# Recommender tower on one core: Gram products of tile 2 ahead of the layers of tile 1, and another split of the last strips

**Profiler page.** The page is one execution under the profiler, slowest core; times in us unless marked ns, Lnnn a source line. Parts: engine busy times, 40 slices in busy tenths (PEclk is TensorE's granted clock), DMA queues, the critical chain, the costliest instruction groups (busy, mean ns, idle before and its releaser), DMA issues.

```text
span 132.9 us, 1860 instructions
## 1 busy us (share of the span) xinstructions
PE 106.4 (80%) x674; PEld 92.5 (70%) x674; DVE 64.7 (49%) x110; ACT 67.6 (51%) x129; POOL 76.8 (58%) x87
## 2 busy tenths in 40 slices
PE   0699999989988799999998998873399675703991
PEld 0385686666857599999897997762399675603991
DVE  5599999577959336776225325233004304220020
ACT  5399798799897245869626534333010413320101
POOL 2788778777778778778778778777772000040000
PEclk9999999999999999999999999999558999655579
DMA  3997466255893122123223122123221000001000
GB/s 71 303 256 179 75 201 184 69 182 125 231 369 110 46 53 64 46 65 97 58 74 100 39 64 58 41 62 83 71 59 39 5 0 0 0 13 47 0 0 1
DMA packets 5690, 11.76 MB, mean 88 GB/s; under 512 B 2582, under 2 KB 3050, under 8 KB 5682
## 3 DMA queue, kind: packets, MB, share of 16 engines
q1 hardware_dynamic: 3080, 6.52, 16.1%
q0 software_dynamic: 2528, 5.07, 15.7%
q10 hardware_dynamic: 74, 0.07, 0.2%
HBM read 10.86 MB, written 0.00 MB: 82 GB/s over the span
## 4 chain that ended last, share of the span: by engine, by line
PE 66%; SPq 10%; DMA 8%; ACT 5%; issue 4%; DVE 3%; ACTq 2%
PE ps_gram L310 23%; PE ps_gram L365 15%; PE ps_h_bank L392 12%; SPq L237 9%; DMA dots<-sums_even 3%; DMA dense<-in_r_dense_features 3%; PE ps_h_bank L403 3%; ACT sums_even L703 3%; PE ps_act L344 2%; PE ps_dve L344 2%; PE ps_gram L301 2%; ACTq L723 2%; PE ps_h_bank L378 2%; DMA dots<-table 2%; DVE table L565 2%
## 5 line engine op out<-in xcount | busy, mean ns | idle before, releaser
L282 POOL DMA_INDIRECT rows<-in_cold,cold_rows x76 | 74.3, 977 | 25.0 <-issue 22.2
L365 PE MATMUL ps_gram<-vecs 128*128 128x108 f32 x256 | 32.5, 281 | 5.7 <-DVE vecs L515 2.8
L365 PEld LDWEIGHTS ps_gram<-vecs 128*128 128x128 f32 x256 | 30.6, 196 | 7.3 <-ACT vecs L644 2.9
L310 PE MATMUL ps_gram<-one_hot,table_hi 125*128 125x512 f32 x58 | 23.8, 430 | 1.8 <-issue 1.8
L392 PE MATMUL ps_h_bank<-dots,w_dots 128*128 128x128 f32 x96 | 16.6, 351 | 10.1 <-DMA dots<-table 5.4
L527 DVE TENSOR_TENSOR one_hot<-ps_gram,row_id 125x1024 fp32r<-125x1024 f32 (+1 forms) x22 | 23.0, 1095 | 0.8 <-PE ps_h_bank L301 0.8
L392 PEld LDWEIGHTS ps_h_bank<-dots,w_dots 128*128 128x128 f32 x96 | 15.9, 261 | 10.7 <-DMA dots<-table 5.6
L310 PE MATMUL ps_gram<-one_hot,table_lo 125*128 125x512 f32 x58 | 22.7, 411 | 0.0
L565 DVE COPY table<-ps_gram 27x216 f32<-27x216 f32 (+1 forms) x20 | 9.2, 459 | 15.2 <-PE ps_gram L365 15.0
L703 ACT COPY sums_even<-ps_gram 27x216 f32<-27x216 f32 (+1 forms) x20 | 9.4, 470 | 12.1 <-PE ps_gram L365 12.0
L310 PEld LDWEIGHTS ps_gram<-one_hot,table_hi 125*128 125x128 f32 x58 | 10.9, 197 | 6.2 <-issue 3.3
(11 more groups left out here) (45 smaller groups left out, 95.0 us busy)
## 6 DMA issues: line engine op xcount, KB each, us to landing
table<-in_tbl SPq DMA_DIRECT2D x6, 448.0 KB
rows<-in_cold,cold_rows POOLq DMA_INDIRECT x76, 2.5
w_dots<-in_w_dots SPq DMA_DIRECT2D x1, 768.0 KB, 5.3
table<-in_tbl SPq DMA_DIRECT2D x1, 560.0 KB
w_dense<-in_w_dense SPq DMA_DIRECT2D x1, 512.0 KB, 3.9
w<-in_W_top SPq DMA_DIRECT2D x1, 512.0 KB, 8.1
table<-in_tbl SPq DMA_DIRECT2D x6, 52.0 KB
dense<-in_r_dense_features SPq DMA_DIRECT2D x1, 256.0 KB, 4.2
```

The source lines that it names most:

```text
L282: pool.indirect_dma_start(out=rows[:, t % ROW_SETS, n, :], out_offset=None, in_=ins["cold"], in_offset=bass.IndirectOffsetOnAxis(ap=cold_r ...
L310: return pe.matmul(ps_pick[:, i % 2, :], part[0:KP, (STEP_AT[i] + k) % PART_STEPS, :], one_hot[0:KP, (STEP_AT[i] + k) % HOT_STEPS, :], sta ...
L365: last = pe.matmul(ps_gram[:, part % 2 * BANKS + g // PER_BANK, c0:c0 + COLS], vecs[:, t % 2, p0:p0 + QUADS, :], vecs[:, t % 2, p0:p0 + QU ...
```

**Timings so far.**

| | us |
|---|---|
| median of 3 runs | 134.63 (133.74 to 137.7) |
| time of the profiled execution | 134.76 |
| its span in the profile | 132.9 |
| PE busy | 106.4 |
| DVE busy, ACT busy | 64.7, 67.6 |
| POOL busy | 76.8 |

**Computes.**

```python
e = jnp.stack([tbl_0[ids[:, 0]], ..., tbl_25[ids[:, 25]]], axis=1)      # 512 x 26 x 128
sd = jnp.einsum('bfd,bd->bf', e, r_dense_features)
ss = jnp.einsum('bfd,bgd->bfg', e, e)                                   # pairs f < g of it
z = jnp.concatenate([r_dense_features, sd, pairs], axis=1)
h = jnp.concatenate([z, r_dense_features], axis=1)
h = jnp.maximum(h @ W_top1 + b_top1, 0.0)                               # 607 -> 512
h = jnp.maximum(h @ W_top2 + b_top2, 0.0)                               # 512 -> 256
y = h @ W_top3                                                          # 256 -> 1
```

**Patch.** On PE, the transposes of batches 4 and 5 of tile 2 and its Gram parts 2 and 3 now stand ahead of `layer_1(1)`; before, each stood between two steps of tile 1's layers. In tile 3 some transposes come earlier. DVE and ACT follow in the same order. The last strips are split 3 on SP, 2 on ACT and 4 on POOL. A new step `fill(18)` makes 18 products of the identity with itself, whose results nobody reads, between the last Gram part and `layer_1(3)`. The last tile's layer 2 writes to two banks of `ps_gram`, so that two products of the DVE bank can stand ahead of the wait for DVE's half of `h1`. On DVE the first padding memset moves behind `cold_rows`.

```diff
+        def h2_places(t):
+            return (ps_h2_dve, ps_h2_act) if t < TILES - 1 else (ps_gram[:, 0, 0:P], ps_gram[:, 1, 0:P])
...
-            move_strips(3, range(0, STRIPS, 3))
+            move_strips(3, (0, 3, 6))
...
-            for q in range(2, STRIPS, 3):
+            for q in (1, 4, 7, 8):
                 dst, src = strip(t, q)
                 pool.dma_start(dst, src).then_inc(s_dots_pool, 16)
...
+            def fill(n):
+                pe.wait_ge(s_dve_read, uses_to(TILES - 1, 4))
+                for _ in range(n):
+                    pe.matmul(ps_dve[:, 0, :], ident[:, :], ident[:, :], start=True, stop=True)
             def layer_2(t):
+                h2_dve, h2_act = h2_places(t)
+                first = (2, 3) if t == TILES - 1 else ()
                 pe.wait_ge(s_h_act_read, t * 2 + 2)
                 for c in (2, 3):
-                    pe.matmul(ps_h2_act, w2[:, c, P:2 * P], h1[:, c, :], start=(c == 2), stop=False)
+                    pe.matmul(h2_act, w2[:, c, P:2 * P], h1[:, c, :], start=(c == 2), stop=False)
+                for c in first:
+                    pe.matmul(h2_dve, w2[:, c, 0:P], h1[:, c, :], start=(c == 2), stop=False)
                 pe.wait_ge(s_h_dve_read, t * 2 + 2)
-                for c in (2, 3, 0, 1):
-                    last = pe.matmul(ps_h2_dve, w2[:, c, 0:P], h1[:, c, :], start=(c == 2), stop=(c == 1))
+                for c in (0, 1) if first else (2, 3, 0, 1):
+                    last = pe.matmul(h2_dve, w2[:, c, 0:P], h1[:, c, :], start=(c == 2), stop=(c == 1))
...
             dve.wait_ge(s_ident, 1)
             nc.vector.tensor_copy(ones_row[:, :, :], ident[0:NHOT, 0:NHOT].unsqueeze(2).to_broadcast([NHOT, NHOT, P])
                                   ).then_inc(s_ones_row, 1)
-            nc.vector.memset(vecs[:, 0, :, SLOTS:PITCH], 0.0).then_inc(s_pad, 1)
...
+            nc.vector.memset(vecs[:, 0, :, SLOTS:PITCH], 0.0).then_inc(s_pad, 1)
             nc.vector.memset(vecs[:, 1, :, SLOTS:PITCH], 0.0).then_inc(s_pad, 1)
...
-            move_strips(3, range(1, STRIPS, 3))
+            for q in (2, 5):
+                dst, src = strip(TILES - 1, q)
+                act.dma_start(dst, src).then_inc(s_dots[TILES - 1], 16)
```

More of the change, by code:

```diff
@@ L395, in layer_1 @@
                     last.then_inc(s_done, 1)
+            def fill(n):
+                pe.wait_ge(s_dve_read, uses_to(TILES - 1, 4))
+                for _ in range(n):
+                    pe.matmul(ps_dve[:, 0, :], ident[:, :], ident[:, :], start=True, stop=True)
             def layer_2(t):
+                h2_dve, h2_act = h2_places(t)
+                first = (2, 3) if t == TILES - 1 else ()
                 pe.wait_ge(s_h_act_read, t * 2 + 2)
                 for c in (2, 3):
-                    pe.matmul(ps_h2_act, w2[:, c, P:2 * P], h1[:, c, :], start=(c == 2), stop=False)
+                    pe.matmul(h2_act, w2[:, c, P:2 * P], h1[:, c, :], start=(c == 2), stop=False)
+                for c in first:
+                    pe.matmul(h2_dve, w2[:, c, 0:P], h1[:, c, :], start=(c == 2), stop=False)
                 pe.wait_ge(s_h_dve_read, t * 2 + 2)
-                for c in (2, 3, 0, 1):
-                    last = pe.matmul(ps_h2_dve, w2[:, c, 0:P], h1[:, c, :], start=(c == 2), stop=(c == 1))
+                for c in (0, 1) if first else (2, 3, 0, 1):
+                    last = pe.matmul(h2_dve, w2[:, c, 0:P], h1[:, c, :], start=(c == 2), stop=(c == 1))
                 last.then_inc(s_h2_dve, 1)
                 for c in (0, 1):
-                    last = pe.matmul(ps_h2_act, w2[:, c, P:2 * P], h1[:, c, :], start=False, stop=(c == 1))
+                    last = pe.matmul(h2_act, w2[:, c, P:2 * P], h1[:, c, :], start=False, stop=(c == 1))
                 last.then_inc(s_h2_act, 1)
@@ L469, in _ @@
             transposes(2, 3)
+            transposes(2, 4)
+            gram(2, 2)
+            transposes(2, 5)
+            gram(2, 3, 0)
+            gram(2, 3, 1)
             layer_1(1)
-            gram(2, 2)
+            transposes(3, 0)
             layer_2(1)
-            transposes(2, 4)
-            gram(2, 3, 0)
             layer_3(1)
-            transposes(2, 5)
-            gram(2, 3, 1)
+            transposes(3, 1)
             layer_1_dense(2)
-            transposes(3, 0)
-            transposes(3, 1)
             gram(3, 0)
@@ L486, in _ @@
             layer_3(2)
+            transposes(3, 3)
             layer_1_dense(3)
-            transposes(3, 3)
             gram(3, 2)
             transposes(3, 4)
+            transposes(3, 5)
             gram(3, 3, 0)
-            transposes(3, 5)
             gram(3, 3, 1)
+            fill(18)
             layer_1(3)
@@ L605, in _ @@
             read_sums(2, 1)
+            read_transposed(2, 4)
+            read_sums(2, 2)
+            read_sums(2, 3, 0)
+            read_sums(2, 3, 1)
             relu_1(1)
-            read_sums(2, 2)
+            read_transposed(3, 0)
             relu_2(1)
-            read_transposed(2, 4)
-            read_sums(2, 3, 0)
             read_y(1)
-            read_sums(2, 3, 1)
-            read_transposed(3, 0)
             read_sums(3, 0)
@@ L715, in relu_2 @@
                 act.wait_ge(s_h2_act, t + 1)
[L716 to L723, removed]
+                nc.scalar.activation(h2[:, 1, :], h2_places(t)[1], ACT.Relu, bias=b2[:, 1:2]).then_inc(s_h2_act_read, 1)
             read_sums(0, 0)
@@ L745, in _ @@
             read_transposed(2, 3)
+            read_sums(2, 2)
+            read_transposed(2, 5)
+            read_sums(2, 3, 0)
+            read_sums(2, 3, 1)
             relu_1(1)
-            read_sums(2, 2)
             relu_2(1)
-            read_sums(2, 3, 0)
-            read_transposed(2, 5)
-            read_sums(2, 3, 1)
             read_transposed(3, 1)
@@ L758, in _ @@
             read_sums(3, 2)
+            read_transposed(3, 5)
             read_sums(3, 3, 0)
-            read_transposed(3, 5)
             read_sums(3, 3, 1)
-            move_strips(3, range(1, STRIPS, 3))
+            act.wait_ge(s_sums_dve, chunks_to(TILES - 1, PARTS - 1))
+            act.wait_ge(s_sums_act, chunks_to(TILES - 1, PARTS - 1))
+            for q in (2, 5):
+                dst, src = strip(TILES - 1, q)
+                act.dma_start(dst, src).then_inc(s_dots[TILES - 1], 16)
             relu_1(3)
```

6 lines of the change are left out of this document (3 added, 3 removed).

**Predicted.** Behind 76 us, two strip waits, the copies between tile 3's Gram parts and the low clock behind each cost time. Strips' start 106.65 + 12.2 = 118.85 us span, with 1.86 outside 120.7 us; range 119.5 to 122.

**After the run.** The changed kernel takes 121.71 us in the median of four runs (121.51 to 126.12), against 134.19 for the kernel before (132.94 to 137.7) beside it. The forecast was 120.7, with 119.5 to 122 for its sum. The profiled execution took 121.51 us, with a span of 119.6 (1.9 outside it). From the profiled execution before, 134.76, that is 13.25 us less; 14.1 were forecast.

A forecast was written before the change was run, and what follows sets the result against it.

The forecast's parts named there:

- Tile 2 and its wait: Tile 2's Gram parts ahead of tile 1's layers: layer 1 of tile 2 starts at 91.0, 4.4 us earlier.
- The clock in layer 1 of tile 2: Layer 1 of tile 2 runs at the high clock, the idle 4.3 us being gone: 2.6 us gained.
- Tile 3: Reordered Gram parts of tile 3: the last strips start at 106.65 in place of 117.33, 10.7 us earlier.
- Gathers: POOL's gathers: last one there at 102.3; `cold_rows` moved brings the chain about 0.5 us earlier, taken as worth 0.
- a sign of being wrong: In the profile after, PE's transposes waiting for gathers over 1 us would show the forecast wrong.
- The last strips: Strips ahead of layer 1 of tile 3, two on ACT, four on POOL: there after 4.1 us, 0.45 gained.
- Fill and tail: Fill's 36 records cost nothing, worth 0 or 2.6 us; tail: layer 1 of tile 3 2.5 off, layer 2 0.45.
- The sum: Whole kernel: 106.65 + 12.2 = 118.85 us span, with 1.86 outside 120.7 us; 14.1 us less, chance 0.76.
- A: Clock falls once more near 104 us in tile 3, as PE waits twice for copies: 125.5 us, chance 0.09.
- C: Tile 2's gap stays: strips sharing DMA queues with gathers land 2 us late, clock falls; 125.4 us, chance 0.06.
- D: Slower: clock falls in tile 2's new wait at 76 us and never rises; up to 155 us, chance 0.02.
- B: Gathers become the bound: a 5.8 us last landing moves later steps up to 3.3; 124.0 us, chance 0.07.

The follow-up runs named there:

- both experiments on tile 2: The kernel before with only tile 2's new order, 128.05 us; the changed kernel with tile 2 back in the old order, 128.58 us.
- the one with the late dense part: Changed kernel with tile 3's dense part behind Gram part 2 and batch 4's transposes, batch 3's transposes and copy earlier: 122.38 us median.

**Why the prediction was right, point by point.**

**Tile 2 and its wait.** Forecast: layer 1 of tile 2 starts at 91.0, with the strips arriving as PE asks. It started at 91.32, and the chain has PE's own work ahead of it, not a strip. The strips of tile 2 left at 82.67 (forecast 82.7). The 0.3 us are missing from my count of PE's records: on the chain layer 3 took 0.58, the dense part 0.97 and the Gram part 1.86 us, where 0.111 a record gives 0.44, 0.89 and 1.78. The last strip was there hardly before PE, so without these 0.3 us PE would probably have waited for it. The gain of the start is 4.0, forecast 4.4; that the order alone makes it, both experiments on tile 2 show (3.9 and 4.0).

**The clock in layer 1 of tile 2.** Forecast 2.6 us, measured 2.4 with the wait kept and only the clock changed (2.0 in the kernel with tile 2's old order and all else new).

**Tile 3.** From layer 1 of tile 2 to the last strips I had 15.65 us, and 15.87 came. Both named waits were there: 0.61 for `y`, forecast 0.7, and around batch 5 0.66 for the gather and 0.31 for DVE's copy. Counted as in the forecast, from the records' starts at 0.111 each, the latter is 1.35, forecast 1.3. I had not split this stretch into order and clock. The runs do: 2.8 and 3.3, or 4.1 and 2.0, by which is changed first.

**Gathers.** Here the forecast was right with little to spare, and one of its steps did not hold. With `cold_rows` earlier I took "the whole chain of POOL" for earlier. The chain did begin 0.43 us earlier (3.20 for 3.63), but the last gather was issued at 99.69, hardly ahead of the 99.82 before, and the 14 profiles show no gain at the chain's end. I had that gather in at 102.3; it landed at 103.5, 3.9 us behind its issue, not 2.5. PE waited 0.29 us for gathers in tile 2 and 0.66 in tile 3, less than the 1 us that I had named as a sign of being wrong. The late landing cost next to nothing, since DVE's copy of batch 4 ended only at 104.27; with the old split of the strips, where the last gather was in time, the stretch was 15.86. My "worth 0" for `cold_rows` was neither confirmed nor refuted.

**The last strips.** This is the term that was mis-sized. I wrote "I take 4.1, a gain of 0.45"; it was 4.42 and 0.14. The bound from above, 4.6, held. I had added POOL's landing to its fourth issue and taken all others for earlier. The Trainium skill (DMA: Bandwidth & Descriptors, "Latency and other measured facts") gives a DMA from GpSimd the later first byte, and from that I had worked out, as the case against me, that the gain would be nearly gone. This came nearer than my own figure, but the trace doesn't show its reason: POOL's four strips landed 1.8 to 2.0 us behind their issue, no later than SP's. It is near by luck, as far as these runs tell.

**Fill and tail.** Forecast: 36 records at 0.111, 4.0 us, no cost, clock high, and 2.6 us lost without them. They took 4.20 us beside the strips, and 2.4 us are lost without them. The early products of layer 2 gave 0.42 for 0.45. From the last strips to the span's end the forecast was 12.2, and 12.4 came, all of the difference from the strips.

**The sum.** 118.85 was forecast for the span and 119.6 measured: 0.3 before layer 1 of tile 2, 0.2 in tile 3, 0.3 at the last strips. Measured with the same cuts, the span's 13.3 us are: 4.0 tile 2's wait, 3.3 clock in tiles 2 and 3, 2.8 order in tile 3, 2.4 fill, 0.4 layer 2, 0.1 strips, and 0.3 that no run takes apart. The shares of clock and of tile 3's order hold for this sequence of changes only.

**Rivals.** A, C and D did not come: the clock is at its high level in every slice. In A's stretch PE waited 0.61, 0.66 and 0.31 us, and the clock held. It held over the old order of tile 3 too, in the three kernels with tile 2's gap closed or filled, and over the new order with the gap kept. Why it fell at 114 us in the kernel before, the only one with both, stays open. Against A and D I had set pauses of "about 1 us" and "1.2 us" in 104.6 to 110.6; the trace has 1.08 and 0.68 there, so that argument was weaker than it read. C had strips and gathers share DMA queues. The page lists POOL's DMAs in a queue of their own, 2528 packets before and 2560 after, which is 32 for each of its 79 and 80, so SP's strips are not in it. B came near: PE waited for gathers in the changed kernel, and longer in the one with the memset back, where it was early.

**What to carry to other kernels.**

A gap at a transfer has two prices, the idle time and the work behind it at half the clock. Here they were 4.0 and 2.4 us at one gap, and cheap products nobody reads buy back the second where the first can't be closed. The second price is not fixed: the same gap cost 3.3 us of clock in the kernel before and 2.0 in the changed one, so which of two changes is measured first decides what each seems to be worth. Work that was spread out to cover small waits may be worth more in one piece ahead of a long transfer: the order of tile 2 opened waits of 0.3, 0.6 and 0.5 us and closed one of 4.3. When whole times scatter by 2 us, cut the profiles at the same events and compare stretches; that told 0.1 us apart here.

**What the runs showed that was not expected.**

The start of the program is what scatters. The first Gram product came between 45.5 and 48.4 us in the profiles of kernels whose code up to there is the same but for one memset. Compared here are the changed kernel and the one with the late dense part, whose first Gram products are 2.07 us apart. The second is 0.33 us behind at PE's first transposes (7.04 for 6.71), 0.69 at the next long run of products (12.78 for 12.09) and 2.07 at the end of that run (18.08 for 16.01). Most of the time goes there, where PE multiplies without a pause. Windows of the two:

```profile
12.00:16.00 4.00, 4.00 (x18) 2.99 (x17) 4.00 (x5) 2.99 (x7) 3.28 (x3) 1.00 0.52 144
```

```profile
12.00:16.00 4.00, 4.00 (x10) 2.72 (x10) 3.76 (x4) 1.55 (x3) 3.28 (x3) 1.00 0.56 175
```

PE is busy all 4.00 us in both, with 18 records in the one and 10 in the other, and the granted clock reads 1.00 in both. From 8 to 12 us both have 10 records in 4.00 us. So the second keeps the pace of 0.40 us a record for some microseconds more, when the first is at 0.22. A pace of about a half is what the low clock gave in layer 1 (5.38 for 2.94 us), but the clock reads 1.00: if the clock is the cause, the profile does not show it here, and that was not tested.

The landing of the last gather is the other: 3.9 us in the changed kernel, 3.4 to 3.8 in four others, and 2.5 or 2.6 in seven. For the last two (four strips on SP, memset back) the view gives no landing, but PE started on that gather's rows about 3.4 us behind its issue. No run tells why.
